# Routing the top-2 mixtures by expert, filling the slots beside the first attention, and regrouping two attentions

## The diff under test

- Top-2 mixtures: each token gets two slots in DRAM, one for each chosen expert, with its home row and its weight beside the 128 values. The slots are sorted by expert and padded to 71 tiles of 128. Each tile is turned, multiplied by its expert's first weights (the expert's number is loaded into a register), biased, turned, passed through relu, multiplied by the second weights, weighed and scattered home. The two rows of each token are read back and added.
- The slots of all four mixtures (two of 71 tiles with 130 columns, two of 39 tiles with 129) are filled by DMAs issued at the start of the first attention's phase, ahead of its weights, from a tile cleared while the input is loaded. The phase of constants behind the helical attention is gone.
- Latent attention: both heads' scores are issued together, the masks last; normalising moves from VectorE to GpSimd, the copy of the heads from ScalarE to VectorE, the scale of the queries into the weights once, and the transposes of both heads are issued together.
- Helical attention: the inverse norm is Exp(-0.5 Ln(x)) on ScalarE instead of Sqrt on ScalarE and a reciprocal on VectorE; a factor of 1024 is carried in the helical weights and biases.

```diff
-    with Phase(nc, "rc") as ph:
-        empty = ph.sb("empty", [P, rt.tiles, rt.ROW])
...
                 nc.gpsimd.memset(empty[:], 0.0).then_inc(filled, 1)
...
-            @block.sync
-            def _(sp):
-                sp.wait_ge(emptied, 1)
-                for slots in rt.slots:
-                    sp.dma_start(slots.rearrange("(j p) c -> p j c", p=P), empty[:]).then_inc(stored, 16)
-                sp.wait_ge(stored, 16 * len(rt.slots))
...
+                for slots in rt.slots2:
+                    sp.dma_start(slots.rearrange("(j p) c -> p j c", p=P), empty[:]).then_inc(emptied, 16)
+                for slots in rt.slots:
+                    sp.dma_start(slots.rearrange("(j p) c -> p j c", p=P), empty[:, 0:rt.tiles, 0:rt.ROW]
+                                 ).then_inc(emptied, 16)
                 for p in turns(sp, PAIRS):
                     reached(sp, projected, 3 * BATCH * p)
                     sp.dma_start(w[:], w_dram[:, :, bass.ds(p * P, P)]).then_inc(w_in, 16)
...
+                sp.wait_ge(emptied, 64)
...
+                sp.dma_start(wqs[:], w_q).then_inc(wq_in, 16)
+                sp.wait_ge(wq_scaled, 1)
                 for p in turns(sp, PAIRS):
                     reached(sp, projected, 2 * BATCH * p)
-                    sp.dma_start(w[:, 0, :], w_q[:, bass.ds(p * P, P)]).then_inc(w_in, 16)
+                    sp.dma_start(w[:, 0, :], wqs[:, bass.ds(p * P, P)]).then_inc(w_in, 16)
...
+                def normalise(n, h):
+                    pool.wait_ge(inv_ok, 2 * n + h + 1)
+                    for t, (a, b) in enumerate(((0, P), (P, TRI))):
+                        ins = nc.gpsimd.tensor_tensor(prob[:, h, a:b], prob[:, h, a:b],
+                                                      inv[:, h, t:t + 1].broadcast_to([P, b - a]), ALU.mult)
+                    ins.then_inc(prob_ok, 1)
...
-                def score(n, k, h):
-                    q, kk = (qkv[64 * h:64 * h + 64, k, i, :] for i in range(2))
-                    bank = ps_score[:, h, :]
+                def score(n, k):
+                    def heads():
+                        for h in range(2):
+                            q, kk = (qkv[64 * h:64 * h + 64, k, i, :] for i in range(2))
+                            yield ps_score[:, h, :], q, kk
                     pe.wait_ge(kept, 2 * n + 1)
-                    reached(pe, exp_ok, 2 * (2 * n + h - 1))
-                    nc.tensor.matmul(bank[:, 0:P], q[:, 0:P], kk[:, 0:P], start=True, stop=False)
-                    nc.tensor.matmul(bank[:, 0:P], sh.ident16[:], sh.future16[:], start=False, stop=True)
-                    nc.tensor.matmul(bank[:, P:TRI], q[:, P:SEQ], kk, start=True, stop=False)
-                    nc.tensor.matmul(bank[:, SEQ:TRI], sh.ident16[:], sh.future16[:], start=False,
-                                     stop=True).then_inc(score_mm, 1)
+                    reached(pe, exp_ok, 4 * n)
+                    for bank, q, kk in heads():
+                        nc.tensor.matmul(bank[:, 0:P], q[:, 0:P], kk[:, 0:P], start=True, stop=False)
+                    for bank, q, kk in heads():
+                        nc.tensor.matmul(bank[:, P:TRI], q[:, P:SEQ], kk, start=False, stop=False)
+                    for h in range(2):
+                        bank = ps_score[:, h, :]
+                        nc.tensor.matmul(bank[:, 0:P], sh.ident16[:], sh.future16[:], start=False, stop=False)
+                        nc.tensor.matmul(bank[:, SEQ:TRI], sh.ident16[:], sh.future16[:], start=False,
+                                         stop=True).then_inc(score_mm, 1)
...
                     if a:
-                        score(n - 1, 1 - k, 0)
+                        score(n - 1, 1 - k)
+                    if q:
+                        project(n, k, 0)
                     if o:
+                        turn(n - 2, 0)
                         turn(n - 2, 1)
-                    if a:
-                        score(n - 1, 1 - k, 1)
                     if y:
                         output(n - 3)
                     if q:
-                        project(n, k, 0)
+                        project(n, k, 1)
                     if o:
                         attend(n - 2, k)
-                    if q:
-                        project(n, k, 1)
-                    if a:
-                        turn(n - 1, 0)
...
-                        nc.scalar.activation(qkv[:, k, 0, :], proj[:, 0, 0:SEQ], ACT.Copy, scale=SCALE)
-                        nc.scalar.activation(qkv[:, k, 1, :], proj[:, 0, SEQ:512], ACT.Copy).then_inc(kept, 1)
+                        nc.scalar.activation(qkv[:, k, 0:2, :].rearrange("p i s -> p (i s)"), proj[:, 0, :],
+                                             ACT.Copy).then_inc(kept, 1)
...
+                def heads(n):
+                    dve.wait_ge(out_mm, n + 1)
+                    reached(dve, y_mm, n)
+                    nc.vector.tensor_copy(headsT[:], ps_out[:, 0, 0:SEQ]).then_inc(heads_ok, 1)
...
+    ROUTED = rt.tiles2
+    PARTS = ((0, 4), (4, 20), (20, ROUTED))
...
+                sp.wait_ge(sent, 32 * TILES)
+                tiled = slots.rearrange("(j p) c -> p j c", p=P)
+                for i, (lo, hi) in enumerate(PARTS):
+                    sp.dma_start(xin[:, lo:hi, :], tiled[:, lo:hi, :]).then_inc(arrived[i], 16)
+                for i in range(4):
+                    sp.wait_ge(returned[i], 16 * len(range(i, ROUTED, 4)))
+                back = rt.back[0:2 * TOK, :].rearrange("(k t p) c -> p k t c", p=P, k=2)
+                for i in range(4):
+                    for k in range(2):
+                        sp.dma_start(both[:, k, 8 * i:8 * i + 8, :], back[:, k, 8 * i:8 * i + 8, :]
+                                     ).then_inc(fetched[i], 16)
...
+                for k in range(2):
+                    for t in range(TILES):
+                        pool.wait_ge(copied, CHUNKS * k + t // 4 + 1)
+                        nc.gpsimd.indirect_dma_start(
+                            slots, bass.IndirectOffsetOnAxis(ap=slot[:, k, t:t + 1], axis=0), xr[:, k, t, :], None
+                        ).then_inc(sent, 16)
                 pool.wait_ge(loaded, 80)
-                with pool.Fori(0, CHUNKS) as c:
-                    x = sh.X[:, bass.ds(4 * c, 4), :]
+                for c in range(CHUNKS):
+                    x = sh.X[:, 4 * c:4 * c + 4, :]
                     nc.gpsimd.tensor_tensor(x, x, bet[:].unsqueeze(1).broadcast_to([P, 4, P]), ALU.add).then_inc(shifted, 1)
+                for i, (lo, hi) in enumerate(PARTS):
+                    pool.wait_ge(arrived[i], 16)
+                    nc.gpsimd.tensor_copy(home[:, lo:hi], xin[:, lo:hi, 0]).then_inc(home_ok, 1)
+                    pool.wait_ge(home_ok, i + 1)
+                    for j in range(lo, hi):
+                        pool.wait_ge(y_ok, j + 1)
+                        nc.gpsimd.indirect_dma_start(
+                            rt.back, bass.IndirectOffsetOnAxis(ap=home[:, j:j + 1], axis=0), yout[:, j % 4, :], None
+                        ).then_inc(returned[j % 4], 16)
...
+                def turn_x(j):
+                    pe.wait_ge(arrived[part_of(j)], 16)
+                    reached(pe, x_ok, j - 1)
+                    nc.tensor.transpose(ps_t[:, j % 2, 0:P], xin[:, j, 2:P + 2], sh.ident[:]).then_inc(x_mm, 1)
+                def up(j):
+                    owners[j] = nc.tensor.value_load(owner[0:1, j:j + 1], min_val=0, max_val=E - 1)
+                    pe.wait_ge(x_ok, j + 1)
+                    reached(pe, bias_ok, j - 1)
+                    nc.tensor.matmul(ps_up[:, j % 2, 0:F], xT[:, j % 2, :],
+                                     w1[:, bass.ds(owners[j], 1), :].rearrange("p a c -> p (a c)"),
+                                     start=True, stop=True).then_inc(up_mm, 1)
+                def turn_h(j):
+                    pe.wait_ge(bias_ok, j + 1)
+                    reached(pe, h_ok, j - 1)
+                    for i in range(2):
+                        ins = nc.tensor.transpose(ps_h[:, j % 2, i * P:(i + 1) * P], hid[:, j % 2, i * P:(i + 1) * P],
+                                                  sh.ident[:])
+                    ins.then_inc(h_mm, 1)
+                def lower(j):
+                    pe.wait_ge(h_ok, j + 1)
+                    reached(pe, y_ok, j - 1)
+                    for i in range(2):
+                        ins = nc.tensor.matmul(
+                            ps_y[:, j % 2, 0:P], hidT[:, j % 2, i * P:(i + 1) * P],
+                            w2[:, bass.ds(owners[j], 1), i, :].rearrange("p a c -> p (a c)"),
+                            start=i == 0, stop=i == 1)
+                    ins.then_inc(y_mm, 1)
                 pe.wait_ge(loaded, 80)
-                skewed(pe, N, 1, body, E)
+                pe.wait_ge(owner_ok, 1)
+                pe.wait_ge(b2_ok, CHUNKS)
+                for n in range(ROUTED + 4):
+                    if n < ROUTED:
+                        turn_x(n)
```

(140 more changed lines are left out.)

298 lines of the change are left out of this document (151 added, 147 removed).

## The program it belongs to

```python
# top-2 mixture
logits = x @ Wg + bg
topk_vals, topk_idx = top_k(logits, 2)
topk_w = softmax(topk_vals)
h = relu(einsum('bsd,edf->bsef', x, W1) + b1)      # 8 experts, 128 -> 256
eo = einsum('bsef,efd->bsed', h, W2) + b2          # 256 -> 128
mixed = sum(take_along_axis(eo, topk_idx) * topk_w)
y = mixed + x;  out = gamma * (y - mean(y)) * rsqrt(var(y) + eps) + beta

# latent attention
kv = (x @ w_kv_down) @ w_kv_up;  q = x @ w_q
att = softmax(where(causal, q @ k.T * 64 ** -0.5, -inf));  y = att @ v @ w_out

# helical attention: q and k are widened by Whel to 32 pairs a head,
# each component is divided by its pair's norm, max(sqrt(sum of squares), 1e-12)
attn = softmax(0.5 * dot + 0.5 * helical);  out = attn @ v @ Wo.T + bo
```

## The kernel as it stood

| what | us |
|---|---|
| median of 3 runs | 4605.37 (4603.25 to 4612.34) |
| the profiled execution | 4600.9, span 4599.1 |
| span up to the end of the first attention | about 1250 |
| first top-2 mixture, first gate product to the start of the next layer norm's statistics | 1275.5 to 1570.3 |
| latent attention, first to last projection | 1603.6 to 2388.4 |
| second top-2 mixture, from its first gate product | 2425.4 |
| helical attention, inner loop | about 2810 to 3570 |
| phase of constants and loading of the routed experts | 3605.1 to 3666 |
| top-1 mixtures, from their first logits | 3690.8 and 4422.6 |
| scores of the latent attention, 256 columns (L676), TensorE busy | 178.2 in 512 matmuls |
| scores of the first attention, 256 columns (L390), TensorE busy | 77.5 in 512 matmuls |
| table loads of ScalarE in the helical attention (L1701, L1712) | 80.8 + 79.5 |
| the 39 scatters home of the last mixture, first to last start | 4506.46 to 4575.72 |

### Its profile

The page is one execution under the profiler, slowest core; times in us unless marked ns, Lnnn a source line. Parts: engine busy times, 40 slices in busy tenths (PEclk is TensorE's granted clock), DMA queues, the critical chain, the costliest instruction groups (busy, mean ns, idle before and its releaser), DMA issues. The chain is left out here.

```text
span 4599.1 us, 93352 instructions
## 1 busy us (share of the span) xinstructions
PE 3851.2 (84%) x24738; PEld 3022.9 (66%) x24738; DVE 3002.7 (65%) x9151; ACT 2152.0 (47%) x6005; POOL 1073.1 (23%) x2042
## 2 busy tenths in 40 slices
PE   7999999999889699999988968999999386433267
PEld 5888888888767466666656746888888264322145
DVE  5666666666633566666663345999999245899954
ACT  4555555555523344444442324777777133211123
POOL 1222222222200000000000002333333132466633
PEclk9999999999989899999998989999999588766678
DMA  0000000000000000000000000000000411000003
GB/s 23 4 3 1 4 4 3 1 4 4 0 20 0 3 3 2 2 2 2 4 1 20 0 4 5 6 6 6 6 6 5 76 47 37 1 1 1 1 14 87
DMA packets 79403, 48.07 MB, mean 10 GB/s; under 512 B 20928, under 2 KB 73936, under 8 KB 79280
## 3 DMA queue, kind: packets, MB, share of 16 engines
q1 hardware_dynamic: 74736, 37.40, 3.7%
q0 software_dynamic: 4544, 9.35, 0.6%
HBM read 25.94 MB, written 16.59 MB: 9 GB/s over the span
## 5 line engine op out<-in xcount | busy, mean ns | idle before, releaser
L346 POOL TENSOR_TENSOR aa_prob<-aa_prob,aa_inv 128x128 f32<-128x128 f32 (+1 forms) x512 | 248.5, 506 | 919.1 <-DVE aa_inv L562 914.6
L369 PE MATMUL aa_proj<-aa_xs,aa_w 128*128 128x256 f32 x1280 | 362.5, 398 | 12.4 <-DMA aa_w<-in_L_attn_a_W_qkv 10.9
L753 ACT ACTIVATE ab_prob<-ab_ps_score,ab_low 128x128 f32<-128x128 f32 (+1 forms) x512 | 211.0, 422 | 328.4 <-DVE ab_low L786 328.4
L477 ACT ACTIVATE aa_qkv<-aa_proj 128x512 f32<-128x512 f32 x384 | 229.3, 597 | 258.7 <-PE aa_proj L369 198.1
L1712 ACT ACTIVATE lm_prob<-lm_ps_score,lm_low 128x256 f32<-128x256 f32 x512 | 236.7, 471 | 157.2 <-DVE lm_low L1786 85.3
L1662 PEld LDWEIGHTS lm_ps_out<-la_v,lm_probT 128*128 128x128 f32 x2048 | 253.3, 192 | 73.5 <-issue 65.9
L2050 PE MATMUL dr_bank<-da_rT,da_spread 128*128 (+1 forms) x256 | 96.5, 466 | 244.1 <-ACT dr_RW L2068 237.1
L648 POOL COPY ab_xs<-ab_latT 128x256 f32 (+1 forms) x128 | 51.2, 400 | 1032.6 <-PE ab_proj L665 724.7
L1641 PE MATMUL lm_ps_score<-lm_unit 128*128 128x256 f32 x1024 | 270.2, 387 | 5.5 <-DVE lm_unit L1776 5.5
L1662 PE MATMUL lm_ps_out<-la_v,lm_probT 128*128 (+1 forms) x2048 | 257.5, 252 | 19.4 <-issue 16.3
L369 PEld LDWEIGHTS aa_proj<-aa_xs,aa_w 128*128 128x128 f32 x1280 | 214.1, 191 | 44.7 <-issue 12.7
(11 more groups left out here) (435 smaller groups left out, 10803.4 us busy)
## 6 DMA issues: line engine op xcount, KB each, us to landing
rt_slots<-rc_empty SPq DMA_DIRECT2D x2, 2515.5 KB, 26.2
lm_unit<-la_qk SPq DMA_DIRECT2D x256, 16.0 KB
XN<-rt_back SPq DMA_DIRECT2D x8, 512.0 KB, 6.2
aa_w<-in_L_attn_a_W_qkv SPq DMA_DIRECT2D x8, 384.0 KB, 3.4
out<-X SPq DMA_DIRECT2D x1, 2048.0 KB, 8.7
fc_xin<-rt_slots SPq DMA_DIRECT2D x1, 1483.5 KB, 10.4
fd_xin<-rt_slots SPq DMA_DIRECT2D x1, 1483.5 KB, 10.1
fa_w<-in_L_ffn_W SPq DMA_DIRECT2D x1, 1024.0 KB, 5.4
```

The costliest lines, as they stand in the source:

```text
L346: ins = nc.gpsimd.tensor_tensor(prob[:, h, a:b], prob[:, h, a:b], inv[:, h, t:t + 1].broadcast_to([P, b - a]), ALU.mult)
L369: ins = nc.tensor.matmul(proj[:, i * SEQ:(i + 1) * SEQ], w[:, m, :], xs[:, k, :], start=True, stop=True)
L477: nc.scalar.activation(qkv[:, k, j, :, :].rearrange("p a b -> p (a b)"), proj[:], ACT.Copy, scale=SCALE if j == 0 else 1.0).then_inc(kept, 1)
L753: nc.scalar.activation(prob[:, h, a:b], ps_score[:, h, a:b], ACT.Exp, bias=low[:, h, t:t + 1], accum_out=total[:, h, t:t + 1]).then_inc(ex ...
```

## Forecast, written ahead of the run

Attentions were taken as dense on TensorE or close to it, mixtures on TensorE too, with stages added up between barriers: 4605 - 170 - 50 - 36 - 41 + 98 = 4406 us; predicted 4405 us, range 4310 to 4475.

## On the chip

The edit saved 4.4% of the run time.

The kernel after takes 4401.55 us (median of 4 runs, 4398.53 to 4403.01), the kernel before took 4604.31 us beside it (4591.02 to 4612.34). The ratio is 0.9562 (95% interval 0.9538 to 0.9585), a gain of 203 us. The profiled execution of after has a span of 4401.3 us, that of before 4599.1 us, so the two traces differ by 197.8 us. That is divided as follows.

What follows compares the result with a forecast made beforehand.

Steps and rivals of the forecast that it cites:

- Latent attention, forecast -170: Latent attention: pairing both heads' scores, masks last, cuts a step from 6.2 to about 4.8 us over 128 steps, minus 170 us.
- A term put at nothing: Latent attention: scalar and vector work was said to stay under the step of about 4.8 us, adding no time.
- Fills ahead of the first weights, forecast +98: Start of the first attention: fills queued ahead of its first weights leave TensorE without weights for about 98 us.
- the scaling by size: Slot fills: 35.4 us times 2.82, for 28,160 rows instead of 9,984, gives about 98 us.
- The alternative near 4310 us: Slot fills: if the queue is not in order, the fills are hidden and the kernel ends near 4310 us; no chance given.
- Helical attention, forecast -50: Helical attention: reciprocals and ScalarE's table loads go, leaving TensorE's blocks of about 10.8 of a turn's 11.65 us, minus 50 us.
- TensorE takes over: Helical attention: with VectorE relieved, TensorE's matmul blocks, about 10.8 us a turn, set the pace; minus 50 us.
- Mixtures, forecast -18 each: Top-2 mixtures: the 247 us dense loop gives way to scatters 81, tiles 103 and some 45 us of other work.
- The slower tile of 2.2 us: Top-2 mixtures, slower case: VectorE's register load makes a routed tile 2.2 us, losing 35 us a mixture; slower overall 0.02.
- Constants' stage, forecast -41: Constants' stage behind the helical attention: it goes, with 35.4 us from its fills' issue, 41 us with the memset.
- The rest, forecast 0: Stages whose code is unchanged: no term in the prediction's sum, listed as forecast 0.

## Afterwards

### Why the prediction was mostly right, and where it missed

The main cause of the 203 us gained is the latent attention, 165 us of it, and there the overlap on TensorE of the two heads' score matmuls. These contract over 64 rows each, one head in the upper and one in the lower half of the partitions. Issued side by side, four of them take 0.60 us, where two of one head took 0.59. With the heads' scores issued one head after the other again, and all else of the change kept, the latent attention took 114 us more and the kernel 4515.23 us instead of 4401.55. With the pairing and the masks put last as the only change to the kernel before, the latent attention took 129 us less, and the kernel 4484.09 us instead of 4609.07 beside it. The remaining 36 us of the 165 come from the rest of the regrouping, which was not taken apart: TensorE waited as long in that second kernel as in after (35.5 and 35.0 us), but its transposes were busy 133.3 us there and 105.4 in after. The Trainium skill ("TensorE: Matmul & The Clock Gate", "Part 3: Packing small matmuls — row/col tiling") says that matmuls at different row groups of the array run concurrently; the trace agrees, with 0.60 us for two heads against 0.59 for one.

Point by point:

- **Latent attention, forecast -170: right in size and cause, one wait left out.** A step (one sequence of a pair of heads) was to fall from 6.2 to about 4.8 us, and it is 4.80; the stage gave 165.3. The score block, put at 1.05 us for both heads instead of two of 1.27, is 1.09. But these terms give 1.49 us a step, a step of 4.7 us and 191 us in all, so the 170 does not follow from them. A term put at nothing took part of the blocks' gain back: the other engines were to stay under the step, but TensorE waits 0.27 us a step for the exponentials, 35.0 us in all. Those wait for the transposes that read the single buffer of probabilities (301.5 us of ScalarE's idle time). The view of waits of after, 1661 to 2280 us (waiting engine and line, what it waited for, us in all, times, longest us):

```profile
ACT ab_prob L773 <- PE ab_ps_turn L707: 301.5, 126, 3.7
...
PE ab_ps_score L694 <- ACT ab_prob L773: 35.0, 126, 1.6
```

- **Fills ahead of the first weights, forecast +98: the mechanism right, the size too large.** The slots are filled ahead of the first attention's weights, not hidden beside its work. The first product came at 112.44 us instead of 36.62, +75.8: 73.5 for the wait and 2.3 for constants that took longer. With the fills issued behind the weights, the kernel took 4326.52 us, 75.0 less, and its first product came at 39.21. The step that failed is the scaling by size, 35.4 us times 2.82 (the product is 99.8; the sum used 98). It took the rate of the two small fills of before (5.15 MB in 35.4 us, 145 GB/s, with their start and landing counted) for that of the four (14.60 MB in 73.2 us, 199 GB/s). The Trainium skill ("DMA: Bandwidth & Descriptors", "Queues, rings and completion order") says that descriptors are consumed in ring order on each DMA engine; the trace agrees, with weights that land 73 us later behind the fills than ahead of them.
- **The alternative near 4310 us.** It was given for a queue that is not in order, which would hide the fills. The queue is in order; what hides them is their place. The kernel with the fills behind the weights took 4326.52 us, 75 us less for a wait that was 73 us long, and nothing slowed beside them: the first attention ran 1196.7 us, and 1196.2 without fills beside it.
- **Helical attention, forecast -50: a mis-sized term.** The stage gave 23 us, its loop 19. The forecast let TensorE set the pace as soon as VectorE had less to do, at about 10.8 us a turn (two sequences of a pair of heads). That pace is real but wasn't reached: the turn went from 11.65 to 11.38 us. TensorE was held by the order in the queues. ScalarE did exponentials ahead of the copy of transposes that the next products wait for, and VectorE did 2.22 us of other work (components times inverse norms, and a clamp) ahead of a maximum that the next exponentials wait for. With the order of TensorE and ScalarE changed alone the loop was 721.6 us, with VectorE's alone 727.6, against 723.9; with both 681.8, a turn of 10.74 us, and the kernel 4359.82 us. The failed step is "TensorE takes over": relief of the busiest engine measured -19 in the loop, and -61 (19 and 42) with the queues reordered.
- **Mixtures, forecast -18 each: right in sum.** They gave 20.3 and 17.5 us. The 64 scatters took 80.1 us (81), the 71 tiles 1.51 us each (1.45, so 107 instead of 103). The slower tile of 2.2 us that was feared from VectorE's register load did not come. It is a small gain for a quarter of the matmul work, and each part has its own reason. The scatters go at GpSimd's pace, one in 1.27 us, with TensorE busy 24 of 81 us. In the tiles TensorE is busy 100 of 106 us at the full clock, while GpSimd waits 33 us for their outputs. In the 47 us behind the last tile TensorE does nothing.
- **Constants' stage, forecast -41: right,** -41.2.
- **The rest, forecast 0:** -7.8 us in code that is unchanged, 5.6 of it in the delta-rule attention's loop (376.2 us against 381.8 at the same mean granted clock of 0.67). The cause stays open.

The sum came out at 4401.55 against 4405, nearer than its terms, and that is luck: the fills were put 22 us too dear and the helical gain 27 us too high, and these two misses cancel. The latent term was 5 us too hopeful, and the unchanged code gave 8 us.

### What to carry to other kernels

Work that nothing needs for a millisecond is issued behind the loads that the first matmul waits for, not ahead of them: here that is four DMAs moved and 75 us. Matmuls that contract over 64 rows are issued in pairs on the two halves of the partitions, with the masks behind all of them. When the busiest engine of a loop is relieved, look for what waits in the other in-order queues before crediting the next engine's pace. Where two orders each hold the loop, testing one at a time shows nothing (-2 and +4 us in the loop), and both together -42.

### What the hardware showed that was not expected

- The queue reaches back to the issuer. Behind the fills' 37.74 us of issue, the weights' load took 13.89 us to issue; ahead of them it took 0.60 us. So whatever SyncE was to do next would have been late too (an inference: nothing urgent stood there).
- Four fills in a row moved 199 GB/s where nothing else ran (14.60 MB in the 73.2 us that they delay the first product). Two short ones came to 145 GB/s with start and landing, and to 155 to 188 while they moved. Beside a dense attention the fills were no slower, 197 GB/s from 80 to 100 us, where alone they show 187 in the same stretch. TensorE lost nothing that could be told (1196.7 us, against 1195.5 to 1196.8 in five kernels that fill ahead).
- Kernels that share the code of a stage differed in it by several us, and for one stage the traces show why. The output projection behind the helical loop took 27.9 us in after, at a mean granted clock of 0.58, and 20.5 us at 0.87 in the kernel with the order of TensorE and ScalarE changed; its matmuls took 421 ns (median) in the one and 273 in the other. In the kernels with VectorE's order changed and with both it took 25.1 us at 0.68 and 29.0 at 0.51. The loop ahead of it ran at 1.00, and after a break of 1.2 us the stage begins at 0.50, the lower level; the kernels differ in how soon the upper level comes back (some 23 us in after, 5 in the other), and what decides that is not shown. A gain of that size in a total is not a gain of the edited stage, until the stage's own times show it.
